# Moving two ScalarE casts to later places in a loop of projections ahead of a causal attention

## The diff under test

Before, ScalarE casts the first half of chunk n + 1 behind the copy of product j = 0, and the second half behind that of j = 1. After, the first half is cast behind j = 1 and the second behind j = 3. The casts themselves, and all other work and waits, are the same.

```diff
                     nc.scalar.copy(part[s][0][:, j], PS[:, j, :]).then_inc(hi_ready, 1)
-                    if j < 2 <= n + 1 < NC:
-                        high_rows(n + 1, j)
+                    if j % 2 == 1 and 2 <= n + 1 < NC:
+                        high_rows(n + 1, j // 2)
                 if n + 1 < NC:
                     take_xT(n + 1)
```

## The program it belongs to

```python
# x: (4, 2048, 256) f32; Wq, Wk, Wv, Wo, rhs: (256, 256) f32; 16 heads of 16
x = x + attention(layernorm(x))
x = x + ffn(layernorm(x))

def attention(x):                       # causal, scores scaled by 16 ** -0.5
    q, k, v = split_heads(x @ Wq), split_heads(x @ Wk), split_heads(x @ Wv)
    scores = where(causal, einsum('bhqd,bhkd->bhqk', q, k) * HEAD ** (-0.5), -inf)
    out = einsum('bhqk,bhkd->bhqd', softmax(scores), v)
    return merge_heads(out) @ Wo + bo

def ffn(lhs):                           # rows of lhs and columns of rhs quantised to int8
    q_lhs = clip(round(lhs / lhs_scale), -127, 127); q_rhs = clip(round(rhs / rhs_scale), -127, 127)
    return (q_lhs @ q_rhs) * lhs_scale * rhs_scale
```

## Where the time went without the edit

| | before |
|---|---|
| median of 3 runs | 1671.26 us (1670.0 to 1675.1) |
| profiled execution, its own time | 1670.0 us |
| its span | 1668.2 us |
| TensorE matmul busy | 1562.9 us, 94% |
| VectorE busy | 1522.0 us, 91% |
| ScalarE busy | 1362.6 us, 82% |
| GpSimd busy | 290.9 us, 17% |
| mean granted TensorE clock | 0.981 |

### Its profile

One profiled execution on the slowest core, in us unless ns is written; L12 is line 12 of the kernel. 1 busy time (PEld: TensorE's weight loads), 2 busy tenths in 40 slices (PEclk: granted clock), 3 DMA queues, 4 the chain that ended last, 5 costly groups with the idle time before them and its releaser, 6 DMA issues.

```text
span 1668.2 us, 40684 instructions
## 1 busy us (share of the span) xinstructions
PE 1562.9 (94%) x16715; PEld 623.8 (37%) x16715; DVE 1522.0 (91%) x1839; ACT 1362.6 (82%) x2659; POOL 290.9 (17%) x397
## 2 busy tenths in 40 slices
PE   4799989999999999999999999999999999999965
PEld 2444433333333333333333333333333333344433
DVE  5589889999999999999999999999999999578876
ACT  3355559999999999999999999999999999877651
POOL 5343401211111111111121111120202020100120
PEclk9899999999999999999999999999999999999986
DMA  2454320101121212111111212121212142034532
GB/s 82 141 161 144 124 65 17 51 18 51 43 63 43 63 52 55 57 50 60 47 60 47 60 47 59 47 61 52 62 51 63 48 119 78 15 116 134 154 118 70
DMA packets 105613, 118.79 MB, mean 71 GB/s; under 512 B 20688, under 2 KB 87508, under 8 KB 105428
## 3 DMA queue, kind: packets, MB, share of 16 engines
q1 hardware_dynamic: 105428, 116.19, 23.4%
HBM read 66.81 MB, written 48.76 MB: 69 GB/s over the span
## 4 chain that ended last, share of the span: by engine, by line
DVE 54%; PE 27%; DMA 1%; ACT 1%; issue 1%; SPq 1%; POOL 0%; ACTq 0%; DVEq 0%
DVE pmax L355 46%; PE psum L1155 12%; PE psum L1136 6%; DVE pblk L355 4%; PE psum L263 3%; PE psum L1196 3%; PE psum L277 2%; PE psum L282 2%; DMA f_rs<-inverse_sums 1%; DVE V L1438 1%; ACT prob L1326 1%; DVE V L1457 1%; DVE V L1445 1%; PE psum L1220 1%; DVE f_amax L1463 1%
## 5 line engine op out<-in xcount | busy, mean ns | idle before, releaser
L1326 ACT ACTIVATE prob<-psum 128x512 f32<-128x512 f32 (+1 forms) x2304 | 1180.9, 574 | 136.4 <-PE psum L1136 113.0
L355 DVE TENSOR_REDUCE pmax<-psum 128x2 f32<-128x1024 f32 (+1 forms) x960 | 1100.9, 1216 | 12.7 <-PE psum L282 6.6
L1155 PE MATMUL psum<-prob,V 128*32 128x256 f32 x8704 | 675.7, 391 | 0.0
L1136 PE MATMUL psum<-Q,K 50*128 50x512 f16 (+3 forms) x2560 | 465.1, 350 | 3.8 <-ACT prob L1326 1.0
L1392 POOL TENSOR_SCALAR_AFFINE_SELECT prob<-prob 128x512 f32<-128x512 f32 x256 | 160.6, 640 | 1177.6 <-ACT prob L1326 1175.1
L263 PE MATMUL psum<-K,Q 48*128 48x512 f16 x1536 | 298.4, 384 | 20.3 <-DVE pmax L355 19.4
L1155 PEld LDWEIGHTS psum<-prob,V 128*32 128x32 f32 x8704 | 181.4, 108 | 294.1 <-issue 213.8
L1136 PEld LDWEIGHTS psum<-Q,K 50*128 50x128 f16 x2560 | 174.7, 94 | 251.5 <-ACT prob L1326 185.1
L263 PEld LDWEIGHTS psum<-K,Q 48*128 48x128 f16 x1536 | 74.3, 93 | 265.8 <-DVE pmax L355 219.7
L355 DVE TENSOR_REDUCE pblk<-psum 128x8 f32<-128x1024 f32 x128 | 151.8, 1219 | 5.9 <-PE psum L282 5.7
L282 PE MATMUL psum<-K,Q 48*128 48x512 f16 (+3 forms) x1024 | 129.0, 299 | 0.0
(11 more groups left out here) (122 smaller groups left out, 709.4 us busy)
## 6 DMA issues: line engine op xcount, KB each, us to landing
f_x<-in_L_attn_x SPq DMA_DIRECT2D x32, 512.0 KB, 4.0
unnormalised<-ust SPq DMA_DIRECT2D x64, 256.0 KB, 2.9
q_parts<-part SPq DMA_DIRECT2D x64, 128.0 KB
k_parts<-part SPq DMA_DIRECT2D x64, 128.0 KB
Q<-q_parts SPq DMA_DIRECT2D x128, 64.0 KB, 2.5
K<-k_parts SPq DMA_DIRECT2D x128, 64.0 KB, 2.0
out<-V SPq DMA_DIRECT2D x16, 512.0 KB, 3.3
f_rs<-inverse_sums SPq DMA_DIRECT2D x28, 256.0 KB
```

The costliest lines, as they stand in the source:

```text
L355: nc.vector.tensor_reduce(to, of, axis=AX.X, op=ALU.max).then_inc(M.mx_free, 1)
L1136: m = nc.tensor.matmul(PS[:, SB + i % RING, at:at + n], K[it % 2][rows, pair, kb * P:(kb + 1) * P], Q[it % 2][rows, pair, (c + 1) * CH - n ...
L1155: m = nc.tensor.matmul(PS[32 * h:32 * h + 32, UB, to:to + n], V[:, it // NG * NT + kb, col:col + 32], prob[(it * NSTEP + k) % PRING][:, h, ...
L1326: nc.scalar.activation(prob[g % PRING][:, h, 0:n], PS[:, SB + i % RING, 0:n], ACT.Exp, scale=by).then_inc(exp_done, 1)
```

## Forecast, written ahead of the run

TensorE was taken as close to full in the projections. 12 chunks at 1.35 us give 16 us, n = 1 and n = 14 some 2.2 us each: about 20.5 us more, forecast 1691.5 us, range 1684 to 1700.

## Measured

Slower: a run takes 1.2% more time than it did.

| | before | after |
|---|---|---|
| median | 1671.59 us (1670.0 to 1675.1, 4 runs) | 1691.3 us (1688.56 to 1699.98, 4 runs) |
| ratio to before | | 1.0124, 95% interval 1.0082 to 1.0167 |
| span of the profiled execution | 1668.2 us | 1687.3 us |
| mean granted TensorE clock | 0.981 | 0.976 |

What follows compares the result with a forecast made beforehand.

Steps and rivals of the forecast that it cites:

- The size of the stall: In every touched chunk, the low part is ready at about 141.1 us, so TensorE's transposes start 2.15 us late.
- The part given back: Just behind the transposes, TensorE's 0.8 us wait a chunk for VectorE's reductions goes, leaving a net 1.35 us a chunk.
- VectorE's new wait for the square root: ScalarE issues the square root behind the later copies; VectorE waits for it only about as long as TensorE is late anyway.
- The first cast: ScalarE's cast of the first half, moved behind j = 1, is still early enough; no cost charged.
- The other side: VectorE, not TensorE, paces a chunk and turns cover the stall: about 1675 us, no change; chance within 0.3% 0.05.
- The term for the first chunks: n = 1 has few or no turns to absorb the stall, some 2.2 us; chunks with turns lose 1.35 us each.
- The term for n = 14: The last touched chunk has few or no turns to absorb anything, some 2.2 us.
- the attention and behind: The attention behind the projections starts later by the summed loss, about 20.5 us, and is itself unchanged.
- the largest term: Chunks with turns, 12 in the prediction, lose 2.15 - 0.8 = 1.35 us each, 16 us together.

## Review

### Why the prediction of 1691.5 us met the measured 1691.3, and where two of its terms did not

**The cause of the outcome** is the second cast alone. Moved behind the fourth product it leaves ScalarE's copy (0.59 us), the cast (0.62) and GpSimd's subtraction (1.15) to run one behind the other while TensorE, the engine that sets the pace here, has nothing left before the transposes, and stands idle for about 2.1 us in each of 14 chunks. With the second cast alone moved, the kernel took 1694.06 us, ratio to before 1.0130 (1.0105 to 1.0155); with the first cast alone moved 1671.43, ratio 0.9995 (0.9984 to 1.0007).

**The size of the stall was right.** The prediction added up 2.15 us a chunk from the copy, the cast and the subtraction; most chunks of the trace after show 2.10 or 2.11. It spoke of a cast more than three microseconds ahead of the transposes, but the chain behind the cast had less to spare. GpSimd's two subtractions of that chunk before were

```profile
135.19 2.44 POOL L623 TENSOR_TENSOR f_us<-f_x,f_us 128x512 f16<-128x512 f32 x2 [0.55 <-ACT f_us L794]
```

and ended at 137.63, 1.33 us ahead of the transposes at 138.96. ScalarE's copies of the products j = 1, 2 and 3 start at 135.30, 137.02 and 138.75. So the place behind the third product is 1.72 us later and leaves a stall of 0.39, and the place behind the fourth is 3.45 later and leaves 2.12; the traces show 0.38 and 2.11.

**The part given back was right.** It said that TensorE's wait of 0.8 us for VectorE's reductions, just behind the transposes, would go, which left 1.35 us a chunk. A chunk with the clock at full speed grew from 11.70 us (transposes at 127.26 and 138.96) to 13.01 (134.47 and 147.48), by 1.31. Where the wait before was another one, the growth was too: with a wait of 1.38 us a chunk grew by 0.64 (stall 2.01), with 0.51 by 1.59 (stall 2.10), with 0.42 by 1.69 (stall 2.11). With the second cast moved only as far as behind the third product the stall was 0.38 us, the wait behind it fell from 0.80 to 0.34, and the time stayed at 1671.86 us, ratio 0.9997 (0.9986 to 1.0008). So the slack is real, and it is spent first. VectorE's new wait for the square root, 12.5 us in all, added nothing to that: at full clock the chunks grew by the stall less the old wait, as the prediction put it.

**The first cast** was still early enough, as the prediction said, but for three short waits, 2.1 us together, in the trace with the first cast alone moved.

**The other side did not come.** The strongest case against the prediction was that VectorE sets the pace and covers the whole stall, for about 1675 us. It covered what TensorE had waited for it, mostly 0.8 of 2.1 us, and not the whole.

**The term for the first chunks was wrong.** The prediction charged 2.2 us for n = 1 and 1.35 each for n = 2 and 3, 4.9 in all. There TensorE had stood idle for 9.0 us in three waits, which go back in part to the input's DMA: VectorE waits about 5 us for it in either kernel. Of these 9.0 us 2.7 were left, and stalls of 6.3 us made the transposes of chunk 4 only 0.4 us late. With the casts late for these three chunks alone, the kernel took 1672.67 us, ratio 1.0004 (0.9992 to 1.0015).

**The term for n = 14 was wrong too.** The prediction said that this chunk, the last that is touched, had nothing to absorb 2.2 us. It had a wait of another kind: VectorE combined the first maxima there, slowed by GpSimd's subtractions, and TensorE waited 1.53 us for it. The late casts move the subtractions away and the wait goes. With the casts late for this chunk alone the transposes came 0.58 us later than their distance to the chunk before had been (13.27 against 12.69 us), and the kernel took 1673.08 us, ratio 1.0002 (0.9991 to 1.0013).

**A cost was missing: the clock.** The prediction put it at nothing. After five of the 14 stalls the transposes took longer than their usual 1.07 us; two of these lie in the first chunks, where the lag at chunk 4 is 0.4 us whatever they cost. In the stretches behind the three others the granted clock is 0.89, 0.89 and 0.92, which mixes time at 1.2 GHz with time at 2.4; before, it is 1.00 in all three. With matmuls put into the stalls the same stretches ran at 1.00 and were 1.56, 1.54 and 1.57 us shorter. With the second cast alone moved, the same three stretches showed 0.89, 0.89 and 0.92 again. The Trainium skill, page "TensorE: Matmul & The Clock Gate", section "What's actually happening", says that TensorE's clock is gated down by default and that its own activity releases it. The traces agree with that rule: 0.89, 0.89 and 0.92 with the stalls left idle, 1.00 with them filled. In the time of the whole kernel the filling is not resolved: 1689.49 us, ratio 1.0107 (1.0086 to 1.0128), against 1.0124 (1.0082 to 1.0167) of the changed kernel; its trace gains 4.7 us in the three stretches and loses 1.9 in the first chunks, where its input landed 1.2 us later. How much of the 19.7 us the clock costs from run to run is therefore open.

The sum, in the two traces, as what each interval adds to the lag:

| interval | predicted | trace |
|---|---|---|
| first three stalls, to the transposes of chunk 4 | 4.9 | 0.4 |
| ten chunks, to those of chunk 14 | 13.5 | 16.4, of it 3.1 clock |
| to those of chunk 15 | 2.2 | -0.3 |
| to the attention | 0 | 1.5, clock |
| the attention and behind | 0 | 1.1 |
| all | 20.6 | 19.1 |

The row of ten chunks holds the 1.56 us of clock that were lost right behind the third stall. Without the 3.1 us of clock the ten chunks grew by 13.3, or 1.33 each. The closeness of the total is thus partly luck: 7.0 us too much in two terms, and 4.6 of clock and 1.1 that no run here attributes left out. What was sound is the largest term, ten chunks at 2.1 less 0.8 us. The forecast itself is 0.3 us below its own sum, as 1671.26 plus 20.5 is 1691.8 and not 1691.5. Chunk 15 shows -0.3 and not the 0.58 of the run with that chunk alone, because the 0.8 us of slack in that interval was already spent by the stall before.

### What to carry to other kernels

Off the critical path is not a property of an instruction but of its place: a cast whose chain ended 1.3 us before it was needed became a stall of 2.1 us when it was put 3.45 us later, behind the last work that its consumer could have done meanwhile. Count the chain from the new place to the consumer (here copy, cast, subtraction), take off the nearest wait that the stall makes superfluous, and charge only the rest. Then go through the stages one by one: where another wait, such as an input's arrival, sets the pace, the same stall cost 0.4 us in place of 4.9, so a price per iteration must not be multiplied by all iterations.

### What the runs showed of the hardware

VectorE's f32 copy of 128x16 elements took 1.04 us where it ran beside GpSimd's subtraction, and 0.17 without it; the scaling of 128x64 took 0.81 and 0.20. Both ended as a subtraction did: the two subtractions, 1.16 us each, run from 207.44 to 209.89, the first to 208.6; the copy ends at 208.63 and the scaling at 209.94. The reduction between them took 0.42 in either case. The Trainium skill, page "SBUF — State Buffer", section "Who interferes with whom", states that copies and `tensor_scalar` of VectorE can take a port pair that is shared with GpSimd and then block for GpSimd's whole instruction, and that a `tensor_reduce` on this chip never contends. The rows here agree on all three.

The second surprise is that idle stretches of about 2 us in an engine that is otherwise full were followed by a lower clock at some chunks and not at others: after stalls of 1.93 us at 78.78 and 2.10 at 147.48, not after those of 2.11 at 93.96 and 134.47. A second trace repeats it: with the second cast alone moved, the transposes took 1.30 and 1.68 us at the first two chunks (78.62 and 147.30) and 1.07 at the other two. What sets these chunks apart is not shown.
